# Twelve early sequences in place of ten, a sum every three expert tiles, and half of each later sum on TensorE

**Profile.** One profiled execution on the slowest core, in us unless ns is written; L12 is line 12 of the kernel. 1 busy time (PEld: TensorE's weight loads), 2 busy tenths in 40 slices (PEclk: granted clock), 3 DMA queues, 4 the chain that ended last, 5 costly groups with the idle time before them and its releaser, 6 DMA issues.

```text
span 728.9 us, 19497 instructions
## 1 busy us (share of the span) xinstructions
PE 648.8 (89%) x4811; PEld 516.6 (71%) x4811; DVE 544.2 (75%) x1851; ACT 480.4 (66%) x1219; POOL 456.1 (63%) x681
## 2 busy tenths in 40 slices
PE   7899999999999999999987889888799999999850
PEld 4466666566666666666655879888789999998850
DVE  3788888988999889898894745564556666877846
ACT  5858787788877787777862734444444655576656
POOL 5034478778787777887878455555445444666761
PEclk9999999999999999999999989999999999999985
DMA  9450010111101111111102222222222222545526
GB/s 249 135 197 16 16 45 25 36 34 41 45 27 38 34 38 45 31 34 38 34 31 52 54 66 65 67 64 76 70 75 71 68 68 68 150 153 157 160 69 250
DMA packets 56668, 54.50 MB, mean 75 GB/s; under 512 B 9562, under 2 KB 45918, under 8 KB 56304
## 3 DMA queue, kind: packets, MB, share of 16 engines
q1 hardware_dynamic: 45840, 33.67, 16.8%
q0 software_dynamic: 8416, 16.93, 6.9%
q10 hardware_dynamic: 2304, 2.65, 1.0%
HBM read 31.05 MB, written 22.63 MB: 74 GB/s over the span
## 4 chain that ended last, share of the span: by engine, by line
PE 36%; POOL 26%; issue 18%; DVE 6%; ACT 5%; another core or an unknown queue 2%; POOLq 2%; DMA 2%; DVEq 1%; SPq 0%; ACTq 0%
PE p L699 13%; POOL sorted_rows L1716 11%; PE pl L690 8%; POOL gt L1679 4%; PE p L690 4%; POOL Xdd L1729 2%; POOL rstd L1734 2%; POOLq L91 2%; ACT xT L1065 2%; PE pj L520 2%; PE pj L682 1%; POOL moe_rows L1792 1%; POOL decayed L1723 1%; POOL half L1705 1%
## 5 line engine op out<-in xcount | busy, mean ns | idle before, releaser
L1792 POOL DMA_INDIRECT moe_rows<-xT x135 | 134.5, 996 | 119.8 <-DVE xT L1402 78.5
L699 PE MATMUL p<-w,xT 128*128 x1080 | 148.9, 282 | 22.5 <-ACT xT L1065 20.7
L699 PEld LDWEIGHTS p<-w,xT 128*128 128x128 f32 x1080 | 133.6, 195 | 30.1 <-issue 30.1
L1158 DVE SCALAR_TENSOR_TENSOR acc<-pj,conv_w_sb,acc 128x511 f32<-128x511 f32 (+2 forms) x192 | 141.3, 736 | 10.2 <-ACT acc L918 8.4
L1716 POOL DMA_INDIRECT sorted_rows<-pair,slot x128 | 128.3, 1002 | 30.5 <-issue 30.5
L1065 ACT ACTIVATE xT<-pl,b_sb 128x128 f32<-128x128 f32 x360 | 102.0, 369 | 55.2 <-PE p L699 22.8
L1398 DVE TENSOR_TENSOR xT<-p,b_sb 128x128 f32<-128x128 f32 x135 | 39.2, 291 | 102.3 <-remote 46.0
L690 PE MATMUL pl<-xT 128*128 128x128 f32 x720 | 98.0, 278 | 6.2 <-issue 3.5
L690 PEld LDWEIGHTS pl<-xT 128*128 128x128 f32 x720 | 88.9, 194 | 7.4 <-issue 6.9
L1065 ACT ACTIVATE xT<-p,b_sb 128x128 f32<-128x128 f32 x180 | 51.6, 370 | 59.5 <-remote 35.8
L520 PE MATMUL pj<-xT,w_xbc 128*128 128x512 f32 x128 | 66.8, 603 | 0.0
(11 more groups left out here) (253 smaller groups left out, 1338.2 us busy)
## 6 DMA issues: line engine op xcount, KB each, us to landing
xT<-sorted_rows SPq DMA_DIRECT2D x135, 65.0 KB
xres<-in_x SPq DMA_DIRECT2D x16, 256.0 KB, 3.1
w<-in_w SPq DMA_DIRECT2D x2, 2048.0 KB, 10.4
acc<-moe_rows SPq DMA_DIRECT2D x12, 256.0 KB, 3.0
xT<-moe_rows SPq DMA_DIRECT2D x12, 256.0 KB, 6.0
out<-sz ACTq DMA_DIRECT2D x10, 256.0 KB
moe_rows<-xT POOLq DMA_INDIRECT x135
sorted_rows<-pair,slot POOLq DMA_INDIRECT x128
```

What stands on the lines that cost most here:

```text
L699: mm = pe.matmul(y_bank(j)[:, 0:P], hT[j % 4][:, f, :], w2[:, bass.ds(e, 1), f, :].rearrange("p e d -> p (e d)"), start=(f == 0), stop=(f ...
L1158: ins = dve.scalar_tensor_tensor(out=acc[:, k, j:TOKS], in0=pj[k % 2][:, 0:TOKS - j], scalar=conv_w[:, k, TAPS - 1 - j:TAPS - j], in1=acc[ ...
L1792: pool.indirect_dma_start(out=moe_rows[:, :], out_offset=bass.IndirectOffsetOnAxis(xs[k][:, P:P + 1].bitcast(I32), 0), in_=ye[j % 8], in_o ...
```

**Old kernel.**

| what | value |
|---|---|
| median of 3 runs | 736.65 us (735.09 to 737.05) |
| the profiled execution's own time | 731.0 us |
| its span, first to last instruction | 728.9 us |
| mean granted TensorE clock | 0.972 of 2.4 GHz |
| busy: PE, PEld, DVE, ACT, POOL | 89%, 71%, 75%, 66%, 63% |
| the tiles | to 704 us; the rest of the span is late sums |

**Computes.**

```python
gates = sigmoid(u @ centroids.T)                  # [tokens, 8]
topk_vals, topk_idx = top_k(gates, 2)             # two experts a token
h    = gelu(einsum('nd,edf->enf', u, W1) + b1)    # 128 -> 512, float32
outs = einsum('enf,efd->end', h, W2) + b2         # 512 -> 128
out  = einsum('ne,end->nd', gates, outs)          # two terms a token
x    = layernorm(x + out, axis=-1)
```

**Change tried.** It changes six things.

1. `EARLY` goes from 10 to 12 and `COVER` from 88 to 104. Four sequences, not six, wait for the last tile.
2. `FIN_TILES` goes from 4 to 3, and `FIN_AT`, which is `COVER + 7`, from 95 to 111. Only the first seven sequences (`BESIDE`) are added beside tiles, one every three tiles, at tiles 111 to 129. Sequences 7 to 11 are added behind the last tile, ahead of the four late ones.
3. DVE takes moments and variance of sequence n-1 in the tile in which it adds n (three tiles behind its own add, as before), and POOL's root now stands four tiles behind the add, not five. ACT's finish stays eight tiles behind. It finishes five sequences beside tiles, not eight.
4. Sequences 6 to 15 (`ROOTED` and on) take the root on ACT and the reciprocal on DVE, as only the late ones did.
5. From sequence 7 on, TensorE adds chunks 0 and 1: two matmuls against the identity into one of three PSUM banks. DVE adds chunks 2 and 3 in SBUF. Statistics and finish read chunks 0 and 1 from PSUM. POOL adds nothing any more from sequence 7 on.
6. SP's load of sequence n needs only the add of n-4, no longer its variance.

```diff
-EARLY = 10
+EARLY = 12
+BESIDE = 7
-COVER = 88
+COVER = 104
-POOL_SUMS = 13
+POOL_SUMS = BESIDE
+ROOTED = BESIDE - 1
+ON_PE = NC // 2
-FIN_TILES = 4
+FIN_TILES = 3
...
+        def sum_bank(n):
+            return h_bank[(n - POOL_SUMS) % 3]
+        def sum_chunk(n, c):
+            if n >= POOL_SUMS and c < ON_PE:
+                return sum_bank(n)[:, c * P:(c + 1) * P]
+            return summed(n)[:, c, :]
...
                     wait(dq, moe_sum, n - FIN + 1)
-                    wait(dq, fve_ready, n - FIN + 1)
+                    if n >= FIN:
+                        dq.wait_ge(fin_step, FIN_STEPS * (n - FIN) + 1)
...
+            def add_on_pe(n):
+                pe.wait_ge(moe_sum, n)
+                pe.wait_ge(seq_in[n], 48)
+                if n >= POOL_SUMS + 3:
+                    pe.wait_ge(fout_ready, NC * (n - 3) + ON_PE)
+                y = expert_rows(n)
+                for k in range(2):
+                    mm = pe.matmul(sum_bank(n)[:, 0:ON_PE * P], ident[:, :],
+                                   y[:, k, 0:ON_PE].rearrange("p c d -> p (c d)"), start=(k == 0), stop=(k == 1))
+                mm.then_inc(moe_sum, 1)
+            for n in range(POOL_SUMS, SEQS):
+                add_on_pe(n)
...
             for n in range(sent, SEQS):
-                if n == EARLY:
+                if n in (ROOTED, EARLY):
                     late_root(n)
                 finish(n, 0)
-                if EARLY <= n < SEQS - 1:
+                if ROOTED <= n < SEQS - 1 and n + 1 != EARLY:
                     late_root(n + 1)
...
-                if 0 <= n < EARLY and step == 0:
+                if 0 < n <= BESIDE and step == 0:
+                    out_moments(n - 1)
+                    if n <= ROOTED:
+                        out_variance(n - 1)
+                if 0 <= n < BESIDE and step == 0:
                     add_rows(n)
...
-            add_rows(EARLY)
-            for n in range(EARLY, SEQS):
+            add_rows(BESIDE)
+            late_terms(ROOTED)
+            for n in range(BESIDE, SEQS):
                 out_statistics(n)
                 out_moments(n)
+                rows_awaited = n + 1 in (EARLY, EARLY + 1)
+                if rows_awaited:
+                    late_terms(n)
                 if n + 1 < SEQS:
                     add_rows(n + 1)
-                late_terms(n)
+                if not rows_awaited:
+                    late_terms(n)
...
-                if 0 < n < EARLY - 1 and step == 1:
+                if 0 < n < BESIDE and step == 1:
                     root(n - 1)
                 store(j)
-            root(EARLY - 2)
-            root(EARLY - 1)
-            for n in range(EARLY, POOL_SUMS):
-                add_experts(n)
```

More of the change, by code:

```diff
@@ L252, in build, with elsewhere @@
         fnb = [sb(f"fnb{n}", [P, NC]) for n in range(SEQS)]
-        def on_pool(n):
-            return ON_POOL if n < POOL_SUMS else 0
+        def elsewhere(n):
+            return ON_POOL if n < POOL_SUMS else ON_PE
         def expert_rows(n):
@@ L474, in _ @@
                 for k in range(2):
-                    dq.wait_ge(scattered[i][k], 16 * NC * EARLY // 2)
+                    dq.wait_ge(scattered[i][k], 16 * NC * ((EARLY + 1 - i) // 2))
             for j in range(TILES):
@@ L1072, in finish @@
             def finish(n, half):
-                if half == 0 and n < EARLY:
+                if half == 0 and n < ROOTED:
                     act.wait_ge(frs_ready, n + 1)
                     act.wait_ge(fnb_ready, n + 1)
+                elif half == 0:
+                    act.wait_ge(late_scale, 2 * (n - ROOTED + 1))
+                if half == 0 and n < EARLY:
                     wait(act, fin_out[n % FIN], 16 * (n // FIN))
-                elif half == 0:
-                    act.wait_ge(late_scale, 2 * (n - EARLY + 1))
                 for c in range(NC // 2 * half, NC // 2 * (half + 1)):
-                    act.activation(result(n)[:, c, :], summed(n)[:, c, :], ACT.Identity,
+                    act.activation(result(n)[:, c, :], sum_chunk(n, c), ACT.Identity,
                                    bias=fnb[n][:, c:c + 1],
@@ L1520, in add_rows @@
                 y = expert_rows(n)
-                dve.tensor_tensor(summed(n)[:, on_pool(n):NC], y[:, 0, on_pool(n):NC], y[:, 1, on_pool(n):NC],
+                dve.tensor_tensor(summed(n)[:, elsewhere(n):NC], y[:, 0, elsewhere(n):NC], y[:, 1, elsewhere(n):NC],
                                   ALU.add).then_inc(fin_step, 1)
@@ L1526, in out_statistics @@
                 dve.wait_ge(fin_step, FIN_STEPS * n + 1)
-                for c in (*range(on_pool(n), NC), *range(on_pool(n))):
-                    if c < on_pool(n):
+                for c in (*range(elsewhere(n), NC), *range(elsewhere(n))):
+                    if c < elsewhere(n):
                         dve.wait_ge(moe_sum, n + 1)
-                    ins = dve.bn_stats(fst[n][:, c, :], summed(n)[:, c, :])
+                    ins = dve.bn_stats(fst[n][:, c, :], sum_chunk(n, c))
                 ins.then_inc(fin_step, 1)
@@ L1546, in late_terms @@
             def late_terms(n):
-                done = 2 * (n - EARLY)
-                dve.wait_ge(late_std, n - EARLY + 1)
+                done = 2 * (n - ROOTED)
+                dve.wait_ge(late_std, n - ROOTED + 1)
                 dve.reciprocal(frs[n][:, :], frs[n][:, :]).then_inc(late_scale, 1)
@@ L1587, in _ @@
                 n, step = divmod(j - FIN_AT, FIN_TILES)
-                if 0 <= n < EARLY and step == 0:
+                if 0 < n <= BESIDE and step == 0:
[3 more added lines that the diff above has]
+                if 0 <= n < BESIDE and step == 0:
                     add_rows(n)
-                if 0 <= n < EARLY and step == 2:
+                if 0 <= n < BESIDE and step == 2:
                     out_statistics(n)
-                if 0 <= n < EARLY and step == 3:
-                    out_moments(n)
-                    out_variance(n)
                 if j + 4 < TILES:
@@ L1599, in _ @@
                 weigh(j)
-            add_rows(EARLY)
-            for n in range(EARLY, SEQS):
+            add_rows(BESIDE)
+            late_terms(ROOTED)
+            for n in range(BESIDE, SEQS):
                 out_statistics(n)
                 out_moments(n)
+                rows_awaited = n + 1 in (EARLY, EARLY + 1)
+                if rows_awaited:
+                    late_terms(n)
                 if n + 1 < SEQS:
                     add_rows(n + 1)
-                late_terms(n)
+                if not rows_awaited:
+                    late_terms(n)
             n = SEQS - 1
-            dve.wait_ge(late_scale, 2 * (n - EARLY + 1))
+            dve.wait_ge(late_scale, 2 * (n - ROOTED + 1))
             for c in range(NC // 2, NC):
```

**Effect.** Run time went down by 0.54%.

The changed kernel takes 732.2 us (median of 17 runs, 731.29 to 735.65) where the kernel before takes 736.7 beside it (733.74 to 739.73). The ratio is 0.9946, 95% interval 0.9932 to 0.9960: by the ratio 4.0 us less, with 2.9 to 5.0 in the interval; the two medians are 4.5 apart. That is faster by more than the 0.3% that a measurement can tell. The forecast was -1.7 us, 735.0; the sign held, the size was less than half of what was measured. The time lies at the lower end of the range (732.0 to 738.9), 0.2 us inside it, and "faster" had been given 0.38, less than "the same" with 0.48.

A forecast was written before the change was run, and what follows sets the result against it. PE sets the pace at 2.021 us a tile, held up by a loop of root, finish and gelu; behind the last tile ACT and DVE count. -1.3 - 1.7 + 1.3 = -1.7 us, 736.65 to 735.0, range 732.0 to 738.9.

The forecast's parts named there:

- Tiles 95 to 110: Sixteen tiles that lose their sums: 32.3 us at 2.021 a tile instead of 33.6, -1.3 us.
- low end of its sign: Sign of being right: PE's back products of tiles 95 to 110 within 32.0 to 32.8 us.
- Tiles 111 to 130: Seven sums three tiles apart, with slack for POOL's root: 41.0 us instead of 42.70, -1.7 us.
- the last 0.6: In tiles 111 to 130: 0.6 us left above the all-hidden 40.4 for POOL being nearly full.
- Behind the last tile: Last gelu to ACT's end: longer list of ACT, 26.5 less 0.4 for PSUM pieces, against 24.74; +1.3 us.
- The last four tiles I leave as they are: Tiles after 130, before the stretch behind the last tile: no change taken, no term in the sum.
- Carried over as it stands: Whole kernel: the profiled execution's -1.7 us applied to the median, 5.65 us above it, 736.65 to 735.0.
- TensorE's half: Behind the last tile: TensorE's two matmuls a sum, 2.3 us at most, run one sum ahead and cost nothing.
- PSUM reads: Behind the last tile: ACT's pieces 0.044 us cheaper each, -0.4; DVE's statistics nothing added, 0.4 more by the skill.
- Rows late: Rival, tiles 111 to 130: adds wait for row loads, 46.3 us, total +3.6, 740.3; chance 0.14.
- Price kept: Rival, tiles 111 to 130: each sum keeps its 0.45 us, 43.6, total +0.9, 737.5; chance 0.16.
- Hidden wholly: Rival, tiles 111 to 130: sums hide at 2.021 a tile, total -2.3, 734.3 down to 733; chance 0.20.

The follow-up runs named there:

- second profile: Kernel before and changed kernel, each run again without an edit on another chip; ratios to before 1.0001 and 0.9953.
- the finish at nine: SP sends 7 to 11, results 8 to 11 in place, finish nine tiles behind, against the changed kernel; 0.9927 to before, 0.9916 with POOL adding.
- the finish at seven: Changed kernel with ACT's finish seven tiles behind the add instead of eight; ratio to before 0.9987.
- the run with POOL adding: In-place results, SP sends and finish nine tiles behind, plus POOL adding chunks 2 and 3 of sequences 9 to 15 instead of DVE; 0.9916 to before.

**Why the prediction was right, and what it missed.**

**Tiles 95 to 110: -1.3, measured -1.9 and -2.7** (first profile against first, second against second). Right in kind. The term was too small because 33.60 before was the cheap end (34.48 in the second profile). The two profiles of the changed kernel also lie below the 32.0 that the prediction gave as the low end of its sign: 1.98 and 1.99 a tile (31.69 / 16, 31.79 / 16) for 2.021. The other kernels with the same work there took 31.70 to 32.58, so the 32.3 of the sum was a fair figure, and up to 0.9 us of this difference is chance.

**Tiles 111 to 130: -1.7, to 41.0.** Measured 41.71 and 40.30, their mean 41.0. The mechanism was the stated one: slack for the root. It is shown from both sides, by giving the slack to the kernel before (0.9954) and by taking it from the changed one (43.76, with PE's gaps back behind the late finishes). That the mean falls on the forecast to a tenth is luck, with 1.4 us between the two. The reason given for the last 0.6, POOL nearly full, does not hold: the same seven sums and stores fit into 40.04 to 40.08 in three kernels. Pair by pair the gain is 1.0 and 2.9, not 1.7.

**Behind the last tile: +1.3.** Measured from the last gelu, the working held step by step in the first profile: finish 6 at 3.96 (4.0 forecast), finish 7 at 6.77 (6.9), a period of 2.23 to 2.25 (2.32), the root of 12 at 17.7 (18.3), ACT's end at 25.94 (26.1 with the PSUM pieces). But the kernel before took 24.74 and 25.35, and the changed one 25.95 in its second profile, so the cost is +1.2 and +0.6. And the last gelu, from which all this is counted, itself came earlier.

**"The last four tiles I leave as they are" failed.** From tile 131 to the last gelu the kernel before takes 4.62 and 5.73 us, the changed one 3.26 and 3.99. Together with what follows, 29.37 and 31.08 became 29.21 and 29.94: -0.2 and -1.1 where the sum had +1.3. Of the three terms this one missed by most. One thing was there to be counted: in the kernel before, sequence 9 is added ahead of tile 131 and its statistics stand ahead of tile 133, while the changed kernel's last add stands ahead of tile 129. Whether that is why the last gelu comes earlier is not settled, and chance is not ruled out: kernels with the changed one's order of work there took from 3.2 to 4.9, those with the finish at nine 4.3 and 5.4, and the kernel before with more slack still 4.74.

**The carrying over to the median failed too.** "Carried over as it stands" takes for granted that the execution 5.65 us below the median had the ordinary cost in the changed stretches. It had not: the second profile took 3.1 us more from tile 95 on. That one lay 4.0 us over its median, so the ordinary cost stands somewhere between the two. Pair by pair the three stretches give -3.1 and -6.7 where the sum had -1.7, and the time gives -4.0. That the measured time still falls into the range, by 0.2 us, owes something to luck.

**TensorE's half: nothing.** Its sums made nothing wait, and the time without it is the same within the intervals; in the profile without it ACT's end comes 0.9 us later. **PSUM reads.** ACT's finishing pieces take 0.81 for two from PSUM and 0.87 from SBUF, 0.03 each where the Silu row's 0.044 was taken. DVE's statistics take 0.48 for two from either (704.70 and 705.10 above), so "I add nothing" held. The +0.4 that followed from the Trainium skill's fixed cost of PSUM reads (VectorE: DVE Perf Modes, section on the TRN2 errata) does not show in this operation.

**The rivals.** Rows late: no add of the changed kernel waited for a load in either profile, but there is little to spare, for one add waited 0.8 us with the finish at seven. Price kept: excluded by the time (+0.9 was its figure) and spoken against by both profiles of the changed kernel (43.6 was its figure for tiles 111 to 130), but it is what happens when the finish stands three tiles from the root. Hidden wholly: 40.30 in the second profile (40.4 was its figure) and 41.71 in the first, so nearly so; its 734.3 down to 733 is closer to the 732.2 measured than the forecast was. It deserved more of the chance.

**What to carry to other kernels.**

In a pipeline of in-order engines, count the distance between the step that produces late and the step that needs it, round the whole loop, before counting the work: one tile of distance was worth most of this change. Before moving work off an engine that looks full, see whether its gaps belong to a loop through another engine; work that lies in such a gap is free, and taking it out gains nothing (here a round of 2.0 us with and without the add). And take two or more executions of the kernel before as base where a few microseconds matter.

**What was not expected of the hardware.**

- Two executions of the same program differ by 1.3 to 1.4 us from tile 95 to 130, with PE's granted clock at 1.00 in both: 33.60 and 34.48, 42.70 and 43.19 before; 31.69 and 31.79, 41.71 and 40.30 in the changed kernel.
- DVE's batch statistics cost the same from PSUM and SBUF, 0.48 us for two of 128 x 128.
- POOL's sum of 128 x 256 took 0.72 us beside DVE's statistics (708.88) and 1.01 in the one case with a DVE sum at the same time (707.51, the DVE sum at 707.55; the run with POOL adding).
